# First B rows of a selective scan made in SBUF by TensorE and VectorE, and stores of dt moved into the scans' program

### What does this kernel compute?

```python
xs = jnp.stack([x0, x1, x0[..., ::-1], x1[..., ::-1]], axis=1)
x_dbl = jnp.einsum('bkdl,kcd->bkcl', xs, x_proj_w)
dts, Bs, Cs = jnp.split(x_dbl, [r, r + n], axis=2)
dts = jax.nn.softplus(jnp.einsum('bkrl,kdr->bkdl', dts, dt_projs_w) + dt_projs_b[None, :, :, None])
As = -jnp.exp(A_logs).reshape(K, d, n)
def step(hs, inp):
    xt, dt, Bt, Ct = inp
    dA = jnp.exp(dt[..., None] * As)
    hs = hs * dA + (dt * xt)[..., None] * Bt[:, :, None, :]
    y = jnp.einsum('bkdn,bkn->bkd', hs, Ct)
    return (hs, y)
```

### Which lines change?

- The 16 broadcast DMAs of the first step are gone. `pick`, built by GpSimd, holds one-hot columns repeated 64 times; a matmul of it with 16 rows of `xd` gives two B rows of 512 tokens, each on 64 partitions, in a PSUM bank (`spread_row`, 16 matmuls 16 x 128 by 16 x 512, f32). VectorE copies each bank to `reps`.
- To leave two banks for this, the PSUM slots of dt are now 4 banks (`pconv`) and 2 banks (half of `pmix`), and the 12 groups of dt are taken in 16 pieces, of 4 chunks of 512 tokens or of 2. The matmuls of the spread stand between the pieces.
- phase1 issues the loads of x, C and dt for the first channel block alone, and the stores of dt tiles 0 and 1. Loads of dt and x for blocks 1 and 2, and the stores of tiles 2, 3, 5, 4, are issued by phase2's SyncE program, ahead of its loop.

```diff
@@ -159,6 +159,19 @@
         for g in range(NG):
             sp.dma_start(scan_inputs(keep)["ccol"][np * TB:(np + 1) * TB, parity, g, :, :], source[np, :, g]
                          ).then_inc(keep["ccol_loaded"][parity], 16)
+
+
+def dt_places(keep):
+
+    arena = keep["arena"]
+    return [arena[:, 0:L], arena[:, 3 * L:4 * L], arena[:, L:2 * L], arena[:, 2 * L:3 * L], arena[:, 4 * L:5 * L],
+            keep["reps"][:, 2 * L:3 * L]]
+
+
+def store_dt_tile(sp, keep, dts, tile):
+
+    o, q = divmod(tile, ZQ)
+    sp.dma_start(dts[o, q * 128:(q + 1) * 128, :], dt_places(keep)[tile]).then_inc(keep["dt_stored"][tile + 2], 16)
 
 
 def y_tokens(keep, seg):
@@ -228,6 +241,7 @@
         Dsum = d_sums(keep)
         by_rows = keep["reps"][0:HALF, 0:CT * L].rearrange("p (t l) -> p t l", t=CT)
         conv = sb("p1_conv", [HALF, 2, SEG])
+        pick = sb("p1_pick", [NSTATE, NSTATE, DW])
         xd = keep["reps"][:, CT * L:(CT + 1) * L]
         dtr = sb("p1_dtr", [128, 2, CH])
         bst = sb("p1_bst", [C, NCH, 6])
@@ -247,8 +261,7 @@
         x = early[0:C, 0:L]
         padded = early[0:HALF, L:].rearrange("p (t h w) -> p t h w", t=CT, h=PAD)
         by_cols = keep["arena"][0:HALF, L:3 * L].rearrange("p (t l) -> p t l", t=CT)
-        dt_tiles = [keep["arena"][:, 0:L], keep["arena"][:, 3 * L:4 * L], keep["arena"][:, L:2 * L],
-                    keep["arena"][:, 2 * L:3 * L], keep["arena"][:, 4 * L:5 * L], keep["reps"][:, 2 * L:3 * L]]
+        dt_tiles = dt_places(keep)
 
         w_loaded = sem("p1_w_loaded")
         x_loaded = [sem(f"p1_x_loaded_{e}") for e in range(NSEG)]
@@ -276,6 +289,9 @@
         dt_done = sem("p1_dt_done")
         dtr_mm = sem("p1_dtr_mm")
         dtr_done = sem("p1_dtr_done")
+        pick_set = sem("p1_pick_set")
+        rep_mm = sem("p1_rep_mm")
+        rep_out = sem("p1_rep_out")
         cols_stored = keep["cols_stored"]
         block = ctx.enter_context(nc.Block())
         WEIGHTS = 6
@@ -311,9 +327,21 @@
                 return 0, n % 2, n // 2
             return n // (2 * ZQ), n // 2 % ZQ, n % 2
 
-        def slot(n):
-
-            return (pconv if n % 2 == 0 else pmix)[:, :, :].rearrange("p a b -> p (a b)")
+        PIECES = tuple(piece for g in range(0, GROUPS, 3) for piece in ((g, 0, 4), (g + 1, 0, 2), (g + 2, 0, 4), (g + 1, 2, 2)))
+        REPS = 2 * NSTATE // NI
+
+        def pieces_for(n):
+
+            return max(k + 1 for k, piece in enumerate(PIECES) if piece[0] == n)
+
+        def slot(k):
+
+            half = pconv[:, :, :] if k % 2 == 0 else pmix[:, 0:2, :]
+            return half.rearrange("p a b -> p (a b)")
+
+        def rep_bank(k):
+
+            return pmix[:, 2 + k % 2, :]
 
         def rows_bank(e):
 
@@ -340,55 +368,37 @@
                                  ).then_inc(keep["rows_stored"][c - 1], 16)
             for t in range(CT):
                 sp.dma_start(xs[1, t * HALF:(t + 1) * HALF, :], by_cols[:, t, :]).then_inc(cols_stored, 16)
+            sp.wait_ge(rows_out, 2 * NCH)
+            sp.dma_start(rows[0, :, (NSEG - 1) * SEG:], xd[0:DTS, (NSEG - 1) * SEG:]).then_inc(keep["rows_stored"][NSEG - 1], 16)
+            sp.dma_start(rows[1, :, :], xd[DTS:2 * DTS, :]).then_inc(keep["rows_cols_stored"], 16)
             first_tokens = ds(0, SEG)
             sp.wait_ge(keep["xs_stored"][0], 16 * CT)
             fetch_x(sp, keep, xs, 0, 0, 0, first_tokens)
-            sp.wait_ge(keep["rows_stored"][0], 16)
-            fetch_ccol(sp, keep, rows, 0, 0, first_tokens)
-            sp.wait_ge(rows_out, 2 * NCH)
-            sp.dma_start(rows[0, :, (NSEG - 1) * SEG:], xd[0:DTS, (NSEG - 1) * SEG:]).then_inc(keep["rows_stored"][NSEG - 1], 16)
-            sp.dma_start(rows[1, :, :], xd[DTS:2 * DTS, :]).then_inc(keep["rows_cols_stored"], 16)
-            for c in range(NSEG):
-                sp.wait_ge(keep["xs_stored"][c], 16 * CT)
-            sp.wait_ge(rows_mm, NCH)
-            sp.wait_ge(dtr_mm, 2)
 
             def store_half(n):
                 _, q, b = group(n)
-                sp.wait_ge(dt_done, n + 1)
+                sp.wait_ge(dt_done, pieces_for(n))
                 sp.dma_start(dts[0, q * 128:(q + 1) * 128, b * BATCH:(b + 1) * BATCH], dt_tiles[q][:, b * BATCH:(b + 1) * BATCH]
                              ).then_inc(keep["dt_stored"][n], 16)
 
-            def store_tile(tile):
-                o, q = divmod(tile, ZQ)
-                sp.wait_ge(dt_done, 2 * (tile + 1))
-                sp.dma_start(dts[o, q * 128:(q + 1) * 128, :], dt_tiles[tile]).then_inc(keep["dt_stored"][tile + 2], 16)
-
-            fetch_reps(sp, keep, rows, 0, 0, 0, first_tokens)
             store_half(0)
+            sp.wait_ge(keep["rows_stored"][0], 16)
             store_half(1)
-            fetch_reps(sp, keep, rows, 1, 0, 1, first_tokens)
+            fetch_ccol(sp, keep, rows, 0, 0, first_tokens)
             sp.wait_ge(keep["dt_stored"][0], 16)
             fetch_dt(sp, keep, dts, 0, 0, 0, first_tokens)
             store_half(2)
-            fetch_reps(sp, keep, rows, 2, 0, 2, first_tokens)
             store_half(3)
-            fetch_reps(sp, keep, rows, 3, 0, 3, first_tokens)
-            fetch_dt(sp, keep, dts, 1, 0, DW, first_tokens)
-            fetch_x(sp, keep, xs, 1, 0, 1, first_tokens)
-            store_tile(2)
-            store_tile(3)
-            sp.wait_ge(keep["dt_stored"][1], 16)
-            fetch_dt(sp, keep, dts, 2, 0, 2 * DW, first_tokens)
-            fetch_x(sp, keep, xs, 2, 0, 2, first_tokens)
-            store_tile(4)
-            store_tile(5)
             sp.wait_ge(late_loaded, 16 * LATE)
 
         @block.gpsimd
         def _(pool):
             nc.gpsimd.memset(padded[:, :, 0:PAD:PAD - 1, :], 0.0).then_inc(pad_zeroed, 1)
             nc.gpsimd.memset(padded[:, :, 1:PAD - 1, 0:PAD:PAD - 1], 0.0).then_inc(pad_zeroed, 1)
+            pool.wait_ge(w_loaded, 16 * WEIGHTS)
+            pool.wait_ge(pad_zeroed, 2)
+            nc.gpsimd.tensor_copy(pick[:, :, :], keep["ident"][0:NSTATE, 0:NSTATE].unsqueeze(2).broadcast_to([NSTATE, NSTATE, DW])
+                                  ).then_inc(pick_set, 1)
 
         @block.vector
         def _(dve):
@@ -437,6 +447,13 @@
                     nc.vector.scalar_tensor_tensor(result, window(t, c, tap, SR), taps[:, t, tap:tap + 1], source,
                                                    ALU.mult, ALU.add).then_inc(tapped, 1)
                     source = partial
+            for c in range(NSEG):
+                dve.wait_ge(keep["xs_stored"][c], 16 * CT)
+            dve.wait_ge(rows_mm, NCH)
+            dve.wait_ge(dtr_mm, 2)
+            for k in range(REPS):
+                dve.wait_ge(rep_mm, k + 1)
+                nc.vector.tensor_copy(keep["reps"][:, k * CH:(k + 1) * CH], rep_bank(k)).then_inc(rep_out, 1)
 
         @block.scalar
         def _(act):
@@ -480,22 +497,27 @@
                 act.wait_ge(dtr_mm, b + 1)
                 nc.scalar.activation(dtr[:, b, :], pmix[:, 3, :], ACT.Copy).then_inc(dtr_done, 1)
 
-            def take_dt(n):
+            def take_dt(k):
+                n, first, count = PIECES[k]
                 o, q, b = group(n)
-                act.wait_ge(z_mm, n + 1)
+                act.wait_ge(z_mm, k + 1)
                 tile = o * ZQ + q
-                if b == 0 and tile in (2, 3):
-                    act.wait_ge(cols_stored, 16 * CT)
-                if b == 0 and tile == 5:
-                    for c in range(NSEG):
-                        act.wait_ge(keep["rows_stored"][c], 16)
-                    act.wait_ge(keep["rows_cols_stored"], 16)
+                if b == 0 and first == 0:
+                    if tile in (2, 3):
+                        act.wait_ge(cols_stored, 16 * CT)
+                    if tile == 5:
+                        for c in range(NSEG):
+                            act.wait_ge(keep["rows_stored"][c], 16)
+                        act.wait_ge(keep["rows_cols_stored"], 16)
+                        act.wait_ge(rep_mm, REPS)
                 whole = dt_tiles[tile]
                 if o:
-                    place = whole.rearrange("p (w h) -> p w h", h=H)[:, :, b * H // 2:(b + 1) * H // 2]
-                    source = slot(n).rearrange("p (h w) -> p w h", w=W)
+                    at = (4 * b + first) * CR
+                    place = whole.rearrange("p (w h) -> p w h", h=H)[:, :, at:at + count * CR]
+                    source = slot(k)[:, 0:count * CH].rearrange("p (h w) -> p w h", w=W)
                 else:
-                    place, source = whole[:, b * BATCH:(b + 1) * BATCH], slot(n)
+                    at = (4 * b + first) * CH
+                    place, source = whole[:, at:at + count * CH], slot(k)[:, 0:count * CH]
                 nc.scalar.activation(place, source, ACT.Softplus, bias=bdt[:, o, q:q + 1]).then_inc(dt_done, 1)
 
             act.wait_ge(pad_zeroed, 2)
@@ -515,8 +537,8 @@
             for e in range(UNITS - BEHIND - 1, NCH):
                 take_rows(e)
             take_low(1)
```

(50 more changed lines are left out.)

### Where does the old version spend its time?

How to read it: one execution, slowest core, us unless ns; L and a number is a source line. 1 busy time by engine, 2 the same in 40 slices (tenths; PEclk the granted TensorE clock), 3 DMA queues, 4 the chain that set the end, 5 groups by cost and what they waited for, 6 DMA issues and landing times. The chain is left out here.

```text
span 1301.3 us, 39470 instructions; the slowest of 8 cores (1286.8 to 1301.3 us)
## 1 busy us (share of the span) xinstructions
PE 978.0 (75%) x16950; PEld 735.3 (57%) x16950; DVE 1115.2 (86%) x984; ACT 952.1 (73%) x1370; POOL 1034.1 (79%) x365
## 2 busy tenths in 40 slices
PE   5886047797878787777777787877787877889775
PEld 2331036676767566666556665666565656665463
DVE  3880098899989899999999999999999999996877
ACT  2447057697969698888888887878797978887234
POOL 0000099899999899999999999999999999973304
PEclk9997568798979899999999998998999999899976
DMA  3128998667565766766585968767677886611002
GB/s 74 42 71 227 221 311 204 117 132 154 118 147 101 150 129 134 135 121 149 108 155 129 162 140 151 148 140 145 132 166 148 160 141 131 120 35 37 1 1 49
DMA packets 133460, 167.12 MB, mean 128 GB/s; under 512 B 99654, under 2 KB 101414, under 8 KB 132006
## 3 DMA queue, kind: packets, MB, share of 16 engines
q1 hardware_dynamic: 133286, 164.61, 59.8%
HBM read 132.56 MB, written 31.98 MB: 126 GB/s over the span
## 5 line engine op out<-in xcount | busy, mean ns | idle before, releaser
L883 DVE TENSOR_TENSOR_SCAN arena<-dA,early 128x1024 f32<-128x1024 f32 x384 | 870.9, 2318 | 50.9 <-POOL early L834 27.5
L834 POOL TENSOR_TENSOR early<-dtx,reps 128x2048 f32<-128x2048 f32 x192 | 881.0, 4677 | 8.1 <-DVE arena L883 8.1
L1015 PE MATMUL pT<-ident,arena 128*128 128x128 f32 x3072 | 484.2, 305 | 131.6 <-ACT hT L948 66.9
L1015 PEld LDWEIGHTS pT<-ident,arena 128*128 128x128 f32 x3072 | 407.0, 197 | 196.8 <-ACT hT L948 93.5
L942 ACT ACTIVATE dA<-early,Aneg 128x1024 f32<-128x1024 f32 x384 | 432.0, 1125 | 105.2 <-DVE arena L883 95.3
L948 ACT ACTIVATE hT<-pT 128x512 f32<-128x512 f32 x768 | 418.1, 595 | 75.0 <-PE pT L1015 73.9
L1028 PE MATMUL ybank<-hT,arena 128*32 128x64 f32 x12288 | 281.7, 228 | 124.2 <-ACT hT L948 80.0
L1028 PEld LDWEIGHTS ybank<-hT,arena 128*32 128x32 f32 x12288 | 203.5, 113 | 193.5 <-ACT hT L948 112.6
L823 POOL TENSOR_TENSOR dtx<-early 128x1024 f32<-128x1024 f32 x48 | 118.9, 2476 | 160.7 <-POOLq L213 160.7
L865 DVE TENSOR_TENSOR arena<-pmask,early 128x512 f32<-128x512 f32 x128 | 81.0, 675 | 8.5 <-PE ybank L1028 8.5
L887 DVE COPY pmask<-mask 128x32 f32<-128x32 f32 x1 | 0.2, 195 | 69.3 <-PEq L213 69.3
(11 more groups left out here) (147 smaller groups left out, 563.3 us busy)
## 6 DMA issues: line engine op xcount, KB each, us to landing
reps<-rows SPq DMA_DIRECT2D x256, 256.0 KB, 8.0
early<-xs SPq DMA_DIRECT2D x96, 256.0 KB, 5.9
early<-dts SPq DMA_DIRECT2D x96, 256.0 KB, 5.0
ytok<-yout SPq DMA_DIRECT2D x144, 64.0 KB
dts<-arena SPq DMA_DIRECT2D x3, 2048.0 KB, 33.9
yprev<-ytok SPq DMA_DIRECT2D x96, 64.0 KB, 4.7
dts<-arena SPq DMA_DIRECT2D x4, 1024.0 KB, 16.7
xs<-reps SPq DMA_DIRECT2D x8, 384.0 KB, 3.1
```

Source lines behind the costliest of these rows:

```text
L834: nc.gpsimd.tensor_tensor(u[:, P % UP, :, :], dtx2[:, X % 2, :].unsqueeze(1).broadcast_to([128, 2, SEG]), reps[:, rep_slot(step, j), :, :] ...
L883: nc.vector.tensor_tensor_scan(h[:, G % HQ, np, turn], dA[:, U % 2, turn], u[:, U // 2 % UP, U % 2, turn], state[:, col:col + 1] if step % ...
L1015: last = nc.tensor.transpose(pT[:, n % 2, m * 128:(m + 1) * 128], quad[:, 4 * b + m:NP * SEG:TB], keep["ident"][:, :])
```

### How long did it take before?

| what | value |
|---|---|
| time, median of 3 runs | 1305.79 us (1304.36 to 1318.49) |
| profiled execution, its own time | 1302.97 us |
| span in the profile, slowest core / fastest core | 1301.3 / 1286.8 us |
| busy: VectorE, GpSimd, TensorE, ScalarE | 1115.2, 1034.1, 978.0, 952.1 us |
| VectorE's scans, L883, x384 | 870.9 us, 2318 ns each |
| GpSimd's products, L834, x192 | 881.0 us, 4677 ns each |

### Faster or slower?

Faster: a run takes 1.1% less time than it did.

| | kernel before | changed kernel |
|---|---|---|
| time beside each other, first comparison | 1307.51 us (4 runs) | 1290.74 us (1283.64 to 1299.33, 4 runs) |
| ratio, 95% interval | 1 | 0.9889 (0.9847 to 0.9932) |
| time in a second comparison | 1304.06 us (21 runs) | 1296.73 us (10 runs) |
| ratio, 95% interval | 1 | 0.9929 (0.9902 to 0.9957) |
| profiled execution, its own time | 1302.97 us | 1299.33 us |

The change made the kernel 0.7 to 1.1% faster. Each ratio is estimated, with its interval, from the single runs; it is not the quotient of the two medians (0.987 and 0.994). The page of the profile after shows the new work (the spreads, L624, and the copies, L456), fewer broadcasts and a shorter landing of the 2 MB stores (19.7 us in the median); a scan costs what it did (2319 against 2318 ns).

A forecast was written before the change was run, and what follows sets the result against it. The prediction took DMA issues and transfers to bound the kernel where the change acts. A start 24 us earlier, less 4 us for waits on stores and loads, gave -20 us, so 1286 us, within 1277 to 1297 us.

The forecast's parts named there:

- What binds the kernel at the change: From 131 to 162 us: DMA issues and transfers bind, no engine computes; an earlier start of the scans carries to the end.
- The spreads, 15 us of TensorE, and a start near 138 us, 24 us earlier: First program: 16 spreads add some 15 us to TensorE's 15.3 us; it ends near 138 us, scans start 24 us earlier.
- 4 us given back, to waits on stores and loads: In the scans: 4 us of the 24 us earlier start allowed for waits on stores and loads.
- the third quad: Scans needing tile 3 stored: store issued near 144 us, landed near 165 us, quad begins 24 us earlier at 168 us.
- The strongest way to the other side: Half-clock spreads end the first program at 150 us; scans await stores landing 34 us later; 1310 us; no chance of its own.

The follow-up runs named there:

- second comparison: The changed kernel as it is, run again on one chip beside 21 runs of the kernel before: 1296.73 us (10 runs), ratio 0.9929.

### Why was the prediction right in its direction and within its range, and where its steps were off?

The main cause of the gain: the 16 broadcast DMAs of the first scan step, 4 MB while the DMA engines were 92 to 98% busy, are gone. With the broadcasts kept and only the later loads and stores issued by the scans' program, the kernel took 1303.14 us (0.9994 of before); with the broadcasts replaced by matmuls and copies on the chip and those issues left in the first program, 1289.43 us (0.9889). The whole change took 1290.74 us (0.9889), and in a second comparison 1296.73 us (0.9929); 1286 us had been forecast, with 1277 to 1297 us as the range.

- **What binds the kernel at the change.** Said: between 131 and 162 us no engine computes, the next program waits for SyncE's issues, and an earlier start carries to the end. Right, and the runs add what kind of limit it is. Taking the issues out while 4 MB of broadcasts stay ahead of them starts the scans' program as early (at 144.6 us on that kernel's slowest core) and gains nothing: the scans stop at the second quad for the stores, as a whole tile's store takes 39.0 us to land against 19.7 us in the changed kernel. The Trainium skill, page "DMA: Bandwidth & Descriptors", section "Queues, rings and completion order", says that an engine takes the descriptors of a ring in their order; the traces agree: from issue to landing these stores took 19 us less once the 4 MB of broadcasts were gone from ahead of them.
- **The spreads, 15 us of TensorE, and a start near 138 us, 24 us earlier.** This was the mis-sized term. I priced a spread by a row at the upper clock (1.88 us for two matmuls). On the slowest core that held for the first ones (1.88 us for two at 106.5 us); from 112 us on the clock was at its lower level, and the spreads add up to 24.7 us of busy time instead of 15. In the median an instruction of a spread took 1.06 us on five of the eight cores. The scans' program started at 149.0 us on the slowest core and at 142.2 us in the mean of the cores, 13 and 19 us earlier instead of 24. On the fastest core the spreads ran mostly at the upper clock and the start was at 135.2 us. The spreads are not all of it, though. In the mean of the cores the last Softplus ended at 132.3 us before and at 141.9 us in the changed kernel, but at 137.8 us even with 14 of the 16 spreads left out: over half of the delay was not theirs. In that kernel, on core 0, ScalarE waited 5.9 us for TensorE and 4.8 us until the columns of x had been stored from the place it was to write, against 1.8 and 2.1 us in the kernel before. These waits, in a stage cut into 16 pieces and with the clock at 0.54, had been put at nothing.
- **4 us given back, to waits on stores and loads.** The size was near, the reason wrong, so that it was near is luck. No scan of the changed kernel waited for a store of dt: on the slowest core the third quad began earlier by exactly the 13.05 us of the start. (The forecast let the store that this quad needs be issued at 144 us and land near 165 us; its own figures, 33.9 us less 19 us, give 159 us. Nothing in the sum rests on it.) In the mean of the cores 19.0 us at the first scan became 15.3 us at the last (16.5 and 14.5 us in a second profile of the same kernel). What grew are the scans' waits for dA from ScalarE: from the 9th to the 97th scan 15.3 us in the mean of the cores, against 6.4 us before, while their waits for GpSimd fell from 8.1 to 5.0 us. The eight cores' time from the 9th to the 97th scan was 236.0 us at a mean clock of 0.91, against 230.2 us at 0.93 before.
- **The strongest way to the other side.** Said: half clock through the spreads ends the first program at 150 us, and the scans then wait 34 us for late stores. The first half happened on core 0 (149 us). The second did not, since with the broadcasts gone a store lands in 19.7 us. With 14 of the 16 spreads left out, the program started at 136.8 to 140.4 us, and still the kernel took 1291.16 us (0.9883): the spreads cost the start several microseconds, but not a time that these runs can tell. The lower clock by itself was not tried, as no run changed it.

One term was missing: the forecast took the eight cores to gain alike, and the slowest one decides. Over the 21 runs of the kernel before, the span was 1296.4 us on the mean core and 1302.4 us on the slowest; over the ten runs of the second comparison it was 1283.4 and 1293.7 us. So the mean core gained 13.0 us and the slowest only 8.7 us, as the cores now end 20 us apart instead of 13. That the time lay inside the range in both comparisons (1290.74 and 1296.73 us) is owed in part to the width of the range: 20 us less had been forecast, and by the ratios 9 to 15 us were measured. Left open is why the clock was lower early in the scans.

### What carries over to other kernels?

When a queue is full, look for the bytes that can be made on the chip from what is there already; in this kernel 16 small matmuls and 16 copies of 0.69 us took the place of 4 MB of broadcast. Moving an issue to a later program shortens the first one, but the data behind it still come in the order of the queue, so ask at each wait what lands last. Price new matmuls at both levels of the clock, and read the stage on all cores: the slowest one decides, and a change can help it less than the mean core.

### What did the runs show of the hardware?

- TensorE stayed at its lower clock while it had work. On core 0 of the changed kernel, in two stretches of 3 us (the clock is the column behind POOL):

```profile
115.00:118.00 3.00, 3.00 (x6) 1.24 (x6) 0.69 (x1) 1.97 (x1) 0.00 (x0) 0.50 1.02 280
...
133.00:136.00 3.00, 3.00 (x11) 1.16 (x7) 0.54 (x1) 2.19 (x2) 0.00 (x0) 0.50 0.98 406
```

  It had been at 1.00 from 106 to 112 us. The Trainium skill, page "TensorE: Matmul & The Clock Gate", section "Part 1: The HAM clock gate (the "warmup" mystery)", says that the throttled state is the default and that activity releases it. On core 0 no such release shows in over 30 us of rows that call TensorE busy; but the ends of matmuls are modelled, so how busy it was is not certain. On core 3, with the same program, the clock came back to 1.00 at 121 us, which agrees with the page.
- Where the clock was lower, the scans took longer. Over all cores of six profiles (48 pairs), the time from the 9th to the 97th scan goes with the core's clock in that stretch, with a correlation of -0.85 and 1.6 us for each 0.01; the shortest was 226.5 us at a clock of 0.96, the longest 246.0 us at 0.85. Which of the two is the cause, these figures do not tell.
- TensorE stood still where the profile names no releaser ("issue"), and went on just after new instructions had come. Two rows of core 0 of the changed kernel, and the line of its page on DMA queue 8, which moved 133 transfers of 16 KB (2.18 MB) of instructions:

```profile
182.89 0.53 PE L1078 MATMUL ybank<-hT,arena 128*32 128x64 f32 x20 [0.90 <-issue]
190.46 0.31 PE L1078 MATMUL ybank<-hT,arena 128*32 128x64 f32 x4 [2.69 <-issue]
...
q8 instruction: 133, 2.18, 0.8%
```

  The second stop ended 1.4 us behind a transfer of that queue (188.0 to 189.1 us). The clock was 1.00 from 176 to 190 us and 0.50 from 191 to 196 us, and the next scans waited 2.7 and 1.4 us for dA. The kernel before has the same kind of stop later (5.3 us ahead of 213.4 us). In all six profiles, on all cores, from 150 to 1150 us, TensorE has 418 such stops of over 1.5 us, up to 8.2 us long; 416 of them ended 0.9 to 2.2 us behind a transfer of queue 8, though less than a fifth of all time lies so. So, as far as traces can tell, TensorE was waiting for its next instructions. Why these came late, and whether the other DMAs held them up, no run tried.
